# Window and pooled attention on eight cores: taps, inverse sums and the pairing of two images moved between engines

### Which function is being tuned?

```python
# L0
x = x + dwconv(x, lpu_w)                                # nine taps a channel
qn, kn, v = windows(roll(x)) @ qkv_w.T                  # qn, kn divided by their norms
tbl = hard_swish(table @ cpb_w1.T) @ cpb_w2.T           # the gate, 15 x 15 offsets
attn = softmax(qn @ kn.T * scale + 16 * sigmoid(tbl[rpi]) + mask, axis=1)  # axis 1: the heads
x = rs1 * x + ln((attn @ v) @ out_w.T)
h = pw1_w @ x; h = h + dwconv(h, dw_w); h = sr_scale * relu(h) ** 2 + sr_bias
x = rs2 * x + ln(pw2_w @ h)
# L1: shift_conv, then -sum |patch - w|, a norm and relu, three times, with x added
# L2
py1 = relu(bn(conv1x1(x, q1_w, q1_b)))                  # 64 channels
py2 = relu(bn(conv1x1(py1, q2_w, q2_b)))                # 32 channels
e1 = (p1_w @ (py1 @ x.T) + p1_b).T
e2 = p1_w @ (py2 @ py1.T).T + p1_b
energy = e1 @ e2
x = relu(bn(conv3x3(gamma * softmax(max(energy) - energy) @ py2 + x, fus_w)))
# L3
x = x + Wo @ (v @ softmax(q.T @ k / sqrt(C)).T)
```

### What was edited?

The gate is stored by columns, so that its eight windows are read where they lie; the spread copies go, and the mask comes in two transfers of the SP queue. TensorE does seven taps of image 1 and VectorE the last two and the copy out; one tap of image 0 stands ahead of the gate. Three filler products go at the start, two ahead of `project(0)`, and one by the fold; two are added in L2. The sums over heads are added as the exponentials come; image 0's inverse is exp(-ln(sum)) on ScalarE, image 1's stays a reciprocal. `reorder(0)` stands between the sums of image 1. In L2 the images lie side by side on partitions 0 to 63 and 64 to 127: each product takes one half of the rows or the columns of TensorE, py1 and e_out are one operation each, and the bias of the mixed product is a product of its own with one row. The constants for it are copied to the second half by small products ahead of L1's second fold. The diff, cut to its core:

```diff
 SECOND = (0, 2, 3, 1)
-SPANS_ACT = 5
+LOCAL_FIRST = 1
...
 POINTS = 4
-POINT_ORDER, POINTS_AHEAD = (1, 2, 0, 3), (2, 6)
...
+    for half in range(2):
+        sp.dma_start(mask_raw[WT * half:WT * half + WT], dram["mask"][0:C - WT, 0:2 * PAIR + WT]).then_inc(mask_in, 16)
...
+    both = dram["narrow"][:, :]
+    sp.dma_start(narrow[:, :], bass.AP(both.tensor, both.offset, [[0, B]] + [list(n) for n in both.ap])).then_inc(narrow_in, 16)
...
-    pool.wait_ge(gate_dve, 1)
-    expand(pool.tensor_copy, SPANS_ACT, WS).then_inc(spans_pool, 1)
...
-    act.wait_ge(gate_dve, 1)
-    expand(act.copy, 0, SPANS_ACT).then_inc(spans_act, 1)
...
-    act.wait_ge(lpu_pe, 1)
-    act.copy(x1[:, 1, 0:PX], PB[:, 7, 0:PX]).then_inc(x1_act, 1)
-    act.copy(x1[:, 1, PX:PX + SHIFT], PB[:, 7, 0:SHIFT]).then_inc(x1_act, 1)
...
+    act.wait_ge(dw_in[1], 16)
+    act.activation(ffw[:, 1, CENTRE], ffw[:, 1, CENTRE], ACT.Identity, bias=one).then_inc(ready_act, 1)
...
+    act.wait_ge(sums_dve, 1)
+    own.link(act.activation(rsum[:, 0], rsum[:, 0], ACT.Ln))
+    act.activation(rsum[:, 0], rsum[:, 0], ACT.Exp, scale=-1.0).then_inc(rsum_act, 1)
+    own.wait()
     for m in range(HC):
         act.activation(pw2m[:, m], pw2[:, m], ACT.Identity, bias=pw2_mean[:, m:m + 1]).then_inc(pw2m_act, 1)
+    exps(1)
...
-    exps(1)
...
-    for b in range(B):
-        act.wait_ge(q1_pe, b + 1)
-        act.activation(py1[0:C2, b], PB[0:C2, 4 * b, 0:PX], ACT.Relu, bias=bn(bn_bias, 3, 0, C2), scale=bn(bn_scale, 3, 0, C2)).then_inc(py1_act, 1)
+    act.wait_ge(mix_dve, 4)
+    act.wait_ge(q1_pe, B)
+    act.activation(py1[:, :], PB[:, 0, 0:PX], ACT.Relu, bias=twice[:, 1:2], scale=twice[:, 0:1]).then_inc(py1_act, 1)
...
-    act.wait_ge(energy_pe, 2)
-    act.activation(e_out[:, 1], energy(1), ACT.Identity, bias=col("p1b", 0, C2)).then_inc(eout_act, 1)
...
+        if t in taps[1:LOCAL_PE] and t not in DIAG_ACT:
...
+    def local(b, some):
+        acc = rows(x1[:, b, 0:PX])
+        for k in some:
+            tap = shifted(xp, b, taps[k])
+            so_far = tap if k == 0 else rows(PB[:, 7, 0:PX]) if b and k == LOCAL_PE else acc
+            own.link(dve.scalar_tensor_tensor(acc, tap, col("lpu", taps[k]), so_far, ALU.mult, ALU.add))
+        if TAPS - 1 in some:
+            dve.tensor_copy(x1[:, b, PX:PX + SHIFT], x1[:, b, 0:SHIFT]).then_inc(x1_dve, 1)
+    dve.wait_ge(pad_pool, 2)
+    local(0, range(0, LOCAL_FIRST))
     dve.wait_ge(gate_pe, 1)
-    own.link(dve.tensor_scalar(gate[:, :], PB[:, 6, 0:CPB], 3.0, 0.0, ALU.add, ALU.max))
+    by_column = gate[:, :].rearrange("p (c r) -> p c r", c=SIDE)
+    offsets = PB[:, 6, 0:CPB].rearrange("p (r c) -> p c r", c=SIDE)
+    own.link(dve.tensor_scalar(by_column, offsets, 3.0, 0.0, ALU.add, ALU.max))
     own.link(dve.tensor_scalar(gate[:, :], gate[:, :], 6.0, 1.0 / 6.0, ALU.min, ALU.mult))
-    dve.tensor_tensor(gate[:, :], gate[:, :], PB[:, 6, 0:CPB], ALU.mult).then_inc(gate_dve, 1)
-
-    dve.wait_ge(pad_pool, 2)
-    acc = rows(x1[:, 0, 0:PX])
-    for k, t in enumerate(taps):
-        tap = shifted(xp, 0, t)
-        own.link(dve.scalar_tensor_tensor(acc, tap, col("lpu", t), acc if k else tap, ALU.mult, ALU.add))
-    dve.tensor_copy(x1[:, 0, PX:PX + SHIFT], x1[:, 0, 0:SHIFT]).then_inc(x1_dve, 1)
+    dve.tensor_tensor(by_column, by_column, offsets, ALU.mult).then_inc(gate_dve, 1)
+    local(0, range(LOCAL_FIRST, TAPS))
+    dve.wait_ge(lpu_pe, 1)
+    dve.wait_ge(pad_act, 1)
+    local(1, range(LOCAL_PE, TAPS))
...
-    def row_sums(b, some=range(2)):
-
-        for s in some:
-            dve.wait_ge(exp_act, RG * b + 2 * s + 2)
-            by = prob[:, b].rearrange("k r p h i -> k r (p h i)")
-            own.mark(dve.tensor_tensor(head_sums[:, b, s], by[:, 2 * s], by[:, 2 * s + 1], ALU.add))
+    def row_sums(b, some=range(1, RG)):
+        by = prob[:, b].rearrange("k r p h i -> k r (p h i)")
+        for r in some:
+            dve.wait_ge(exp_act, RG * b + r + 1)
+            if r > 1:
+                own.wait()
+            own.mark(dve.tensor_tensor(head_sums[:, b], by[:, 0] if r == 1 else head_sums[:, b], by[:, r], ALU.add))
     def head_total(b):
         own.wait()
-        first = head_sums[:, b, 0]
-        by = first.rearrange("k (p h i) -> k p h i", p=2, h=HG)
-        own.link(dve.tensor_tensor(first, first, head_sums[:, b, 1], ALU.add))
+        by = head_sums[:, b].rearrange("k (p h i) -> k p h i", p=2, h=HG)
         own.link(dve.tensor_tensor(by[:, :, 0:2], by[:, :, 0:2], by[:, :, 2:4], ALU.add))
         dve.tensor_tensor(rsum[:, b].rearrange("k (p i) -> k p i", p=2), by[:, :, 0], by[:, :, 1], ALU.add).then_inc(sums_dve, 1)
...
-    head_reciprocal(0)
+    dve.wait_ge(rsum_act, 1)
     probabilities(0, range(2))
-    row_sums(1)
+    row_sums(1, range(1, 2))
     reorder(0)
+    row_sums(1, range(2, RG))
...
-        dve.tensor_copy(mix[0:C2, 0:C2], p1).then_inc(mix_dve, 1)
+        dve.tensor_copy(mix[:, 0:C2], p1).then_inc(mix_dve, 1)
         dve.wait_ge(fold_pe, 1)
-        dve.tensor_tensor(mix[0:C2, C2:C2 + C4], q2[:, 0:C4], PB[0:C2, 3, 0:C4], ALU.mult).then_inc(mix_dve, 1)
-        dve.tensor_copy(mix[C2:C2 + 1, C2:C2 + C4], PB[C2:C2 + 1, 3, 0:C4]).then_inc(mix_dve, 1)
+        dve.tensor_tensor(mix[:, C2:C2 + C4], q2[:, 0:C4], PB[:, 3, 0:C4], ALU.mult).then_inc(mix_dve, 1)
+        dve.tensor_copy(mix_row[:, C2:C2 + C4], PB[0:1, 3, C4:2 * C4]).then_inc(mix_dve, 1)
+        dve.tensor_copy(twice[:, :], PB[:, 3, 2 * C4:2 * C4 + 3]).then_inc(mix_dve, 1)
...
-    dve.tensor_scalar(e_out[:, 0], energy(0), col("p1b", 0, C2), None, ALU.add).then_inc(eout_dve, 1)
+    dve.tensor_scalar(e_out[:, :], PB[:, 5, PX:PX + EW], twice[:, 2:3], None, ALU.add).then_inc(eout_dve, 1)
...
-    keep_warm(0, 9)
+    keep_warm(0, 6)
...
-            ins = mm(PB[:, 7, 0:PX], diag[:, taps[k]], shifted(xp, 1, taps[k]), start=k == 0, stop=k == TAPS - 1, skip_group_check=True)
-        if TAPS - 1 in some:
...
+    pe.wait_ge(gate_dve, 1)
     for x in range(WS):
-        if x == 0:
-            pe.wait_ge(spans_act, 1)
-        if x == SPANS_ACT:
-            pe.wait_ge(spans_pool, 1)
-        ins = mm(PB[0:WS * SIDE, 3, 0:NH * WS].rearrange("p (s g h x) -> p x g s h", s=2, g=RG // 2, x=WS)[:, x], spans[:, x].rearrange("p k r -> p (k r)"), cw2,
+        ins = mm(PB[0:WS * SIDE, 3, 0:NH * WS].rearrange("p (s g h x) -> p x g s h", s=2, g=RG // 2, x=WS)[:, x], gate[:, SIDE * x:SIDE * x + WS * SIDE], cw2,
                  start=True, stop=True, skip_group_check=True)
     ins.then_inc(tab_pe, 1)
-    local(range(4, 7))
+    local(range(4, LOCAL_PE))
     pe.wait_ge(attn_in, 16)
     for g in range(GR):
         ins = mm(PB[P1 * g:P1 * g + P1, 6, 0:C], same_head[:, ::HD // 2], ident, start=True, stop=True, tile_position=(0, P1 * g), skip_group_check=True)
     ins.then_inc(selt_pe, 1)
     queries_keys(0)
-    local(range(7, TAPS))
...
-    positions(1, (0, 1), range(0, 1))
     less_maximum(0)
-    positions(1, (0, 1), range(1, 2))
+    positions(1, (0, 1))
...
-    keep_warm(3, 4)
+    keep_warm(3, 2)
     project(0)
...
-    mm(PB[0:C2, 3, 0:C4], bn(bn_scale, 4, 0, C4).to_broadcast([C4, C2]), ident[0:C4, 0:C4], start=True, stop=True, tile_position=(0, 0))
-    mm(PB[C2:C2 + P1, 3, 0:C4], bn(bn_bias, 4, 0, C4).to_broadcast([C4, P1]), ident[0:C4, 0:C4], start=True, stop=True, tile_position=(0, C2),
-       skip_group_check=True).then_inc(fold_pe, 1)
-    keep_warm(2, 1)
+    mm(PB[:, 3, 0:C4], bn(bn_scale, 4, 0, C4).to_broadcast([C4, C]), ident[0:C4, 0:C4], start=True, stop=True, tile_position=(0, 0))
+    mm(PB[0:P1, 3, C4:2 * C4], bn(bn_bias, 4, 0, C4).to_broadcast([C4, P1]), ident[0:C4, 0:C4], start=True, stop=True, tile_position=(0, 0), skip_group_check=True)
+    for b in range(B):
+        to = PB[C2 * b:C2 * b + C2, 3, 2 * C4:2 * C4 + 3]
+        mm(to[:, 0:2], ident[0:C2, 0:C2], small[0:C2, 15:22:6], start=True, stop=True, tile_position=(0, C2 * b), skip_group_check=True)
+        ins = mm(to[:, 2:3], ident[0:C2, 0:C2], col("p1b", 0, C2), start=True, stop=True, tile_position=(0, C2 * b), skip_group_check=True)
+    ins.then_inc(fold_pe, 1)
...
+    def mixed_bias(b):
+        for h in range(2):
+            mm(mixed(b)[:, h], one[0:1].to_broadcast([1, C]), mix_row[:, :], start=h == 0, stop=False, skip_group_check=True)
+    mixed_bias(1)
+    pe.wait_ge(late_in, 16)
+    mm(PB[:, 6, 0:C], l3[:, 2 * C:3 * C], l3[:, 3 * C:4 * C], start=True, stop=True)
+    mm(PB[:, 6, C:C + 1], l3[:, 3 * C:4 * C], col("bv"), start=True, stop=True).then_inc(wvo_pe, 1)
+    pe.wait_ge(sum3_dve, B)
+    mixed_bias(0)
     for b in range(B):
         pe.wait_ge(x4_act, b + 1)
-        mm(PB[0:C2, 4 * b, 0:PX], q1, x4[:, b], start=True, stop=True).then_inc(q1_pe, 1)
+        mm(PB[C2 * b:C2 * b + C2, 0, 0:PX], q1, x4[:, b], start=True, stop=True, tile_position=(0, C2 * b), skip_group_check=True).then_inc(q1_pe, 1)
     for b in range(B):
         for h in range(2):
```

(130 more changed lines are left out.)

19 lines of the change are left out of this document (9 added, 10 removed).

### What does the profiler show before the change?

How to read it: one execution, slowest core, us unless ns; L and a number is a source line. 1 busy time by engine, 2 the same in 40 slices (tenths; PEclk the granted TensorE clock), 3 DMA queues, 4 the chain that set the end, 5 groups by cost and what they waited for, 6 DMA issues and landing times.

```text
span 158.8 us, 3434 instructions; the slowest of 8 cores (158.1 to 158.8 us)
## 1 busy us (share of the span) xinstructions
PE 151.4 (95%) x1353; PEld 96.3 (61%) x1353; DVE 125.7 (79%) x326; ACT 98.6 (62%) x225; POOL 24.8 (16%) x50
## 2 busy tenths in 40 slices
PE   6998999899999999999999999999999998999993
PEld 2676665466897897755664454355545445758772
DVE  1795778999698999848998995899999986143782
ACT  3888459643243343558698962899999984450270
POOL 6296060840000013000000000000000004500000
PEclk9999999999999999999999999999999999999999
DMA  4822886000000000000000000000000000000001
GB/s 107 223 62 71 173 241 237 2 4 0 4 0 0 4 0 0 0 0 4 2 0 4 0 0 0 4 2 0 0 4 2 0 0 4 0 2 0 0 0 66
DMA packets 2357, 4.86 MB, mean 31 GB/s; under 512 B 483, under 2 KB 1317, under 8 KB 2341
## 3 DMA queue, kind: packets, MB, share of 16 engines
q1 hardware_dynamic: 2063, 4.37, 10.2%
q10 hardware_dynamic: 278, 0.27, 0.5%
HBM read 4.32 MB, written 0.32 MB: 29 GB/s over the span
## 4 chain that ended last, share of the span: by engine, by line
PE 81%; DVE 13%; ACT 2%; issue 2%; POOL 0%; DVEq 0%; POOLq 0%
PE PB L1302 19%; PE PB L1292 15%; PE PB L1268 10%; PE PB L1430 4%; PE PB L1070 3%; DVE x L745 3%; DVE prob L860 2%; PE PB L1280 2%; PE PB L1334 2%; PE PB L1132 2%; PE PB L1472 2%; PE PB L1094 1%; PE PB L1262 1%; ACT prob L541 1%; PE PB L1479 1%
## 5 line engine op out<-in xcount | busy, mean ns | idle before, releaser
L943 DVE TENSOR_SCALAR prob<-t,adder_pack 128x512 f32<-128x512 f32 (+1 forms) x86 | 33.0, 462 | 0.1
L634 ACT ACTIVATE products<-PB,n3a 128x512 f32<-128x512 f32 x52 | 30.2, 886 | 0.6 <-DVE t L996 0.6
L1302 PE MATMUL PB<-prob,adder_pack 128*32 128x512 f32 x152 | 29.8, 596 | 0.0
L1302 PE MATMUL PB<-products,adder_pack 128*32 128x512 f32 x104 | 29.8, 601 | 0.0
L1292 PE MATMUL PB<-prob,adder_pack 128*32 128x256 f32 (+1 forms) x134 | 21.8, 491 | 0.0
L943 DVE TENSOR_SCALAR prob<-t2p,adder_pack 128x512 f32<-128x512 f32 (+1 forms) x57 | 19.8, 425 | 0.8 <-PE PB L1292 0.7
L1292 PE MATMUL PB<-products,adder_pack 128*32 128x256 f32 (+1 forms) x80 | 20.0, 489 | 0.0
L634 ACT ACTIVATE products<-t2p,n2a 128x512 f32<-128x512 f32 (+1 forms) x34 | 18.4, 623 | 2.4 <-DVE t2p L986 1.4
L1268 PE MATMUL PB<-x2p,ffw 128*128 128x256 f32 x72 | 17.4, 382 | 0.0
L1302 PEld LDWEIGHTS PB<-prob,adder_pack 128*32 128x32 f32 x152 | 12.8, 108 | 5.9 <-issue 2.1
L1268 PEld LDWEIGHTS PB<-x2p,ffw 128*128 128x128 f32 x72 | 13.1, 189 | 1.7
(11 more groups left out here) (279 smaller groups left out, 266.1 us busy)
## 6 DMA issues: line engine op xcount, KB each, us to landing
ffw<-in_dw SPq DMA_DIRECT2D x2, 576.0 KB, 7.3
late_pack<-in_late SPq DMA_DIRECT2D x1, 864.0 KB, 10.2
adder_pack<-in_adder SPq DMA_DIRECT2D x1, 407.5 KB, 8.6
attn_pack<-in_attn SPq DMA_DIRECT2D x1, 386.0 KB, 5.3
ffn_pack<-in_ffn SPq DMA_DIRECT2D x1, 320.0 KB, 3.8
depth_pack<-in_depth SPq DMA_DIRECT2D x1, 274.0 KB, 8.0
x_raw<-in_x SPq DMA_DIRECT2D x2, 128.0 KB, 2.7
pos_rows<-postab SPq DMA_DIRECT2D x1, 256.0 KB, 3.4
```

The costliest lines, as they stand in the source:

```text
L634: act.activation(slot[:, 0:PX] if len(src.shape) == 2 else slot, src, ACT.Abs, bias=bias, scale=0.5).then_inc(unit_act, 1)
L943: dve.tensor_scalar(slot[:, 0:PX] if len(src.shape) == 2 and src.shape[-1] == PX else slot, src, w, None, ALU.max).then_inc(unit_dve, 1)
L1302: ins = mm(PB[P1 * j:P1 * j + P1, 3], sel32[:, P1 - 1 - u % P1:2 * P1 - 1 - u % P1], slot, start=False, stop=False, tile_position=(0, P1 * ...
```

### What were the times without the change?

| | before |
|---|---|
| time, median of three | 160.61 us |
| profiled execution, its own time | 160.56 us |
| span of its slowest core | 158.8 us |
| spans of its cores | 158.1 to 158.8 us |
| TensorE (PE) busy | 151.4 us, 95% |
| VectorE (DVE) busy | 125.7 us, 79% |
| ScalarE (ACT) busy | 98.6 us, 62% |
| GpSimd (POOL) busy | 24.8 us, 16% |
| granted TensorE clock, mean of the core | 1.000 |
| chain that ended last | PE 81%, DVE 13%, ACT 2% |

### What was expected?

TensorE was taken to set the time from 40 us on, with VectorE leading in two places before. Gains of 1.0, 0.8 and 1.4 us sum to 3.2, counted as 3.0: 157.6 us, range 156.6 to 159.2.

### What happened to the run time?

Slower: a run takes 3.6% more time than it did.

The changed kernel takes 166.22 us, the median of four executions (165.36 to 166.89), where the kernel before takes 160.68, also the median of four; the ratio is 1.0357 with the interval 1.0302 to 1.0413. A fifth execution took 168.74 us; with it the median would be 166.78. The prediction was 157.6 us, with 159.2 as its upper bound.

The account below looks back on a forecast made before the run.

Parts of the forecast that it names:

- three of nine filler products at the start: Start, TensorE: dropping them saves about 1.3 us, part of TensorE's list binding at about 11.9 us instead of 12.76.
- way to a slower kernel: Stretch after 40 us: fewer fillers and new gaps halve TensorE's clock, adding 4.4 us, 162.0 us; slower by over 0.3%: 0.04.
- At the start: Up to the first query product: fewer fillers, an early tap, no spread copies, two taps moved to VectorE; gain 1.0 us.
- In the softmax: One addition fewer (0.35 us), 0.87 us reciprocal moved to ScalarE, some 0.4 us new VectorE wait; gain 0.8 us.
- In the pooled attention: Products of 1.05, 1.03, 1.23 and 0.56 us halve (1.9 us), new waits take 0.5 us back; gain 1.4 us.

Follow-up runs that it names:

- the mended kernel: The changed kernel with nine fillers at the start, GpSimd's memsets behind the gate and five more fillers ahead of image 1's attended values: 159.95 us.

### Why was the prediction wrong?

The kernel was forecast at 157.6 us, 3 us faster, and is 5.5 us slower.

**The main cause: the change opened two idle stretches, and behind each TensorE runs at half rate in some cores.** The step that failed: the prediction took three of nine filler products at the start as about 1.3 us saved, and two of four ahead of the first projection as nothing, with no cost in TensorE's rate. With nine fillers again and nothing else undone the changed kernel took 162.2 us instead of 166.2; the kernel before with six fillers instead of nine, and nothing else changed, took 164.3 us instead of 160.75. TensorE starts at half rate, 0.43 us a filler. Nine fillers carry it up to the gate's product and the first local taps of image 1, and it comes to the full rate on the way; with six it falls idle before that. In the kernel before with six fillers it stood idle for 0.70 to 1.11 us just ahead of the taps, and the eight instructions of the first four taps then took 3.75 us in five cores of eight and 1.97 us in the others.

By the traces what counts is the rate with which TensorE goes into the idle stretch. It can be read from the gate's product, 0.54 us at the full rate and 0.96 to 1.12 at half. Leaving out the run with extra fillers between this product and the taps, the traces give 64 cores. In 28 of them the gate's product took 0.77 us or less and the idle time behind it was at most 1.61 us: none lost its rate. In 22 it took 0.96 us or more and 0.67 to 1.63 us of idle time followed: 15 ran the taps at half rate. Two, at 0.65 and 0.71 us, had come to the full rate and lost it, after 1.95 and 2.98 us of idle time. The remaining twelve ran all or most of these taps at the full rate.

With nine fillers again, GpSimd's memsets behind the gate as before and five fillers in the second idle stretch (both below) the changed kernel takes 159.95 us. That is 6.3 us less than as it was made.

The Trainium skill, "TensorE: Matmul & The Clock Gate", section "What's actually happening", says that "the default state is throttled, and activity releases the throttle", and that the monitor's window runs freely and does not start with the kernel. The trace agrees: the two levels are 0.43 and 0.22 us from one filler to the next, the core that loses differs from one execution to the next (163.1 us in core 4, then 164.7 in core 3, 163.4 in core 5, 164.5 in core 6, 165.8 in core 7), and with six fillers in the kernel before two cores with the same starts and 0.77 us of idle time each took 1.97 and 3.75 us.

**A step that was missing: the memsets.** That GpSimd no longer waits for the gate moved the start of a 1.8 us memset from between 7.5 and 8.3 us to between 4.3 and 5.2 us, over VectorE's diagonals, and the prediction did not look at where GpSimd's work would land. The second diagonal ended when the memset did, 2.3 us for two where they take 0.69 us with the memsets put back, and in one core the next memset caught it too (3.44 us, TensorE idle for 2.98). With the memsets alone put back the time fell from 166.2 to 162.6 us; the same memset moved early in the kernel before cost it 1.3 us. The stall is 1.6 us of VectorE, and it moves TensorE's first tap only from 5.9 to 6.5 us in the middle of the eight cores; that the rest of the 3.6 us is rate again is a reading of these two numbers. The Trainium skill, "SBUF — State Buffer", section "Who interferes with whom", states that a `tensor_scalar` in a two-port mode and a GpSimd instruction exclude each other for the whole instruction, and that an operation with two SBUF inputs is not held up by one that only writes. This case agrees with both: the diagonals waited, while with the memsets behind the gate six taps beside them took 3.08 us, 0.51 each, and taps with no memset beside them take 0.48 to 0.53. (Where the memset is early, the one tap right behind the held diagonal has a record of 1.75 us that ends with the diagonal's; it stands behind it in VectorE's list.)

**The clock was seen as a risk, but in the wrong form.** The prediction's way to a slower kernel was half rate in a quarter of the 17.4 us of dense products behind 40 us, for 162.0 us, at 4 per cent for slower as a whole. What came was above all half rate ahead of 20 us: in the profiled execution six of eight cores took 3.0 to 3.8 us for the first eight instructions of the local taps, and two of them stayed at half rate until 18 and 19 us. That the time is that of the slowest of eight makes a loss that is rare in a core nearly certain in a run: with fillers and memsets put back, 16 of 80 core spans were over 158.3 us, and they lay in nine executions of ten. A chance for the kernel has to be reckoned from the chance for a core.

**Step by step, the gains.** At the start 1.0 us was forecast; with fillers and memsets put back the first scores start at 18.77 us in the middle of the eight cores against 19.42 us, so 0.65 us. In the softmax 0.8 us was forecast, and it was nothing: 19.7 us from scores to image 1's attended values before and after. The reciprocal did leave VectorE (0.87 us) and ScalarE hid it. The traces of the kernel with fillers and memsets put back show where the gain went: the pair of probability products that followed took 2.76 us instead of 2.38, since it now ran beside GpSimd's product of 2.62 us; the attended values of image 0 then stood on TensorE behind the subtraction of image 1's maxima, a bias product and two fillers, so that VectorE waited 0.53 us for them; and one addition more stood behind them. Image 0 came 0.8 us sooner, its projection another 0.2 us with two fillers fewer ahead of it, and image 1, which ends the stretch, did not. TensorE therefore stood idle for 1.4 us ahead of image 1's attended values where it had waited 0.38. This is the second idle stretch, and here the rate is lost: the granted clock goes from 1.00 to 0.50 for some 3 us, which costs such a core 1.5 us. The traces show it in two cores of eight in the kernel as changed, in four with the memsets alone put back and in two with the fillers put back too; in that kernel's other executions spans and mean clocks point to one to three cores in nearly every one. Five filler products there took 0.9 us off the time (160.85 to 159.95). In the pooled attention 1.4 us was forecast and 1.0 us came: four products shrank by 1.8 us, close to the 1.9 forecast, and what new waits, the bias products and two fillers took back was 0.8 instead of 0.5 us. With the memsets put back less of it is left: from L1's end to the end of the span it was 27.35 us before, 26.3 as changed and 26.7 in the mended kernel, and why is open.

So with all mended the median span of all cores is 157.5 us against 158.55 us before, a gain of 1.1 us where 3.0 was forecast; the 6.3 us that the stall and the two idle stretches cost the slowest core outweigh it.

### What carries over to other kernels?

Filler products ahead of a kernel's first real work are not spare time: take them out only after looking at TensorE's durations in every core of several executions, since one profile of one core may show nothing. When a wait is dropped, look at what now runs beside it on every engine, GpSimd's memsets against VectorE's copies and scalings above all. And a step that makes one half of a pair sooner opens an idle stretch in front of the other half; fill it or leave it.

### What did the runs show beyond that?

The column of granted clocks can read 1.00 while products run at half rate: in the changed kernel's core 4 eight instructions took 3.78 us instead of 2.00 with a recorded clock of 1.00 throughout, and the kernel before with six fillers shows 1.00 in all cores with five of them at 3.75 us. The same idle time can be harmless or not. At the start up to 1.6 us did nothing to a core that had come to the full rate before it, while 0.7 us was enough for one that had not. Later on the full rate itself was lost behind 1.4 us, at 37.5 to 38.9 us, where TensorE had been busy but for short waits since its first scores; two cores of eight lost it and six with the same wait did not. The kernel before waits there for the same producer for 0.38 us and loses no rate in its profiled execution.
